# First attention of a four-layer kernel: the top-32 mask as a penalty inside an open sum, exponential on eviction

**Trace summary.** The page is one execution under the profiler, slowest core; times in us unless marked ns, Lnnn a source line. Parts: engine busy times, 40 slices in busy tenths (PEclk is TensorE's granted clock), DMA queues, the critical chain, the costliest instruction groups (busy, mean ns, idle before and its releaser), DMA issues.

```text
span 1085.1 us, 16827 instructions
## 1 busy us (share of the span) xinstructions
PE 936.6 (86%) x5726; PEld 711.1 (66%) x5726; DVE 651.1 (60%) x2792; ACT 485.5 (45%) x1191; POOL 248.5 (23%) x279
## 2 busy tenths in 40 slices
PE   3554558999999979899999999898997999987998
PEld 2222336999656649756565656687886888854896
DVE  3999994321666652268586866976606666156434
ACT  2564544433466545557566666431432414312321
POOL 5454660233000011210001300604114011012111
PEclk9777667999999998999999999999998999976999
DMA  8100000223000045840000000001102000001793
GB/s 263 44 1 2 1 1 20 79 79 107 1 1 2 1 134 174 289 182 2 1 1 1 2 1 2 1 1 58 59 1 78 1 20 21 1 29 61 239 337 102
DMA packets 30340, 64.99 MB, mean 60 GB/s; under 512 B 2728, under 2 KB 18992, under 8 KB 29360
## 3 DMA queue, kind: packets, MB, share of 16 engines
q1 hardware_dynamic: 28208, 59.69, 16.1%
q10 hardware_dynamic: 1024, 2.14, 0.6%
q0 software_dynamic: 1024, 2.10, 0.5%
HBM read 58.15 MB, written 5.77 MB: 59 GB/s over the span
## 4 chain that ended last, share of the span: by engine, by line
PE 59%; DVE 26%; ACT 5%; issue 4%; DMA 3%; POOL 2%; SPq 0%; POOLq 0%; DVEq 0%; ACTq 0%
PE ps L891 18%; PE ps L951 5%; PE ps L2060 5%; DVE a_w L647 4%; PE ps L1565 3%; PE ps L1533 3%; PE ps L1550 2%; ACT a_probs L1619 2%; PE ps L1470 2%; DVE a_top L644 2%; DVE a_top L651 2%; PE ps L1585 2%; DVE ps L1686 2%; PE ps L1206 2%; PE ps L1487 2%
## 5 line engine op out<-in xcount | busy, mean ns | idle before, releaser
L1619 ACT ACTIVATE a_probs<-ps,a_negmax 128x320 f32<-128x320 f32 x192 | 98.5, 525 | 56.7 <-DVE a_negmax L1686 28.6
L2072 ACT ACTIVATE f_h<-ps,vecs_sb 128x512 f32<-128x512 f32 x64 | 44.1, 689 | 92.2 <-PE ps L891 92.0
L1533 PE MATMUL ps<-a_k,a_q 64*128 64x320 f32 x384 | 69.6, 467 | 8.9 <-ACT a_probs L1619 8.3
L1686 DVE CUSTOM_DVE_ANT_0 ps<-ps,a_mask 128x320 f32<-128x320 f32 x128 | 58.8, 521 | 29.7 <-PE ps L1533 29.7
L1704 DVE TENSOR_SCALAR a_probs<-a_probs,a_sums 128x320 f32<-128x320 f32 x192 | 65.8, 385 | 3.4
L2177 DVE SCALAR_TENSOR_TENSOR x_res<-ps,r_comb,x_res 128x128 f32<-128x128 f32 x64 | 18.0, 343 | 76.0 <-PE ps L2060 76.0
L1550 PE MATMUL ps<-consts_sb,a_probs 128*128 128x128 f32 x384 | 58.5, 282 | 3.9 <-ACT a_probsT L1627 3.2
L1627 ACT ACTIVATE a_probsT<-ps 128x512 f32<-128x512 f32 x96 | 52.4, 609 | 20.6 <-PE ps L1552 20.6
L951 PEld LDWEIGHTS ps<-wf_sb,f_h 128*128 128x128 f32 x512 | 59.5, 192 | 1.3
L951 PE MATMUL ps<-wf_sb,f_h 128*128 128x128 f32 x512 | 59.9, 276 | 0.0
L1550 PEld LDWEIGHTS ps<-consts_sb,a_probs 128*128 128x128 f32 x384 | 43.7, 143 | 24.7 <-ACT a_probsT L1627 17.2
(11 more groups left out here) (314 smaller groups left out, 2359.1 us busy)
## 6 DMA issues: line engine op xcount, KB each, us to landing
wf_sb<-wf_dram SPq DMA_DIRECT2D x24, 512.0 KB, 3.6
ws_sb<-wf_dram SPq DMA_DIRECT2D x16, 768.0 KB, 5.8
ws_sb<-wf_dram SPq DMA_DIRECT2D x22, 514.0 KB, 5.8
ws_sb<-ws_dram SPq DMA_DIRECT2D x4, 1024.0 KB, 5.7
wa_sb<-wf_dram SPq DMA_DIRECT2D x5, 768.0 KB, 4.4
routed_y<-wf_sb SPq DMA_DIRECT2D x8, 256.0 KB, 5.2
ws_sb<-ws_dram SPq DMA_DIRECT2D x4, 512.0 KB, 6.1
routed_x<-f_w_high SPq DMA_DIRECT2D x2, 704.0 KB, 11.7
```

The source lines that it names most:

```text
L1533: k.nc.tensor.matmul(k.ps[:, m, 0:self.KEYS], k.aq[64 * hh:64 * hh + 64, j, qt * P:(qt + 1) * P], self.keys(hh, j), start=True, stop=True) ...
L1619: k.nc.scalar.activation(k.ap[:, slot, :], k.ps[:, m, 0:self.KEYS], ACT.Exp, bias=k.anm[:, slot:slot + 1], scale=1.0 if self.layer == 1 el ...
L1686: v.tensor_tensor_reduce(sc, sc, mask, -1.0, -NEG, ALU.add, ALU.min, k.anm[:, slot + hh:slot + hh + 1]).then_inc(self.s_mx, 1)
L2072: m = a(k.h[:, half, f, :], src, ACT.Gelu, bias=v("up_b", 4 * FC, e * FC + f), scale=1.0)
```

**Old kernel.**

| what | before |
|---|---|
| time, median of 3 runs (range) | 1084.38 us (1083.7 to 1087.22) |
| the profiled execution: its time, its span | 1086.9 us, 1085.1 us |
| busy over the span: PE, DVE, ACT, POOL | 86%, 60%, 45%, 23% |
| chain that ended last, by engine | PE 59%, DVE 26%, ACT 5% |
| 50 to 150 us of the span (tiles of the attention): DVE busy | 98.27 of 100 us |
| same stretch: PE, ACT, POOL busy | 56.33, 52.90, 59.97 us |
| same stretch: granted TensorE clock, in five parts of 20 us | 0.70, 0.90, 0.59, 0.76, 0.65 |
| exponentials of the attention, L601, x128 | 31.4 us busy, 333 ns each |
| masks on VectorE, L662, x16 | 10.9 us busy, 684 ns each |
| scaled negative maximum, L641, x8 | 3.9 us busy, 482 ns each |
| eviction of four transposed blocks on ScalarE, L613, x16 | 9.7 us busy, 608 ns each |

**Computes.**

```python
scores = jnp.einsum('bhsd,bhnd->bhsn', Q, K) / SCALE
k = min(TOP_K, N)                                   # 32 of 64
topk_scores, topk_indices = jax.lax.top_k(scores, k)
sparse_weights = jax.nn.softmax(topk_scores, axis=-1)
sel_V = jnp.take_along_axis(V[:, :, None, :, :], topk_indices[..., None], axis=3)
context = jnp.einsum('bhsk,bhskd->bhsd', sparse_weights, sel_V)
```

**Modification.** The exponential moves behind the transposition. ScalarE now writes scores minus maximum (Identity with a bias) where it wrote exponentials. TensorE transposes these by a product with the identity into a sum that is left open, ScalarE turns the key counts into an excess (Relu, 16 new instructions), TensorE adds to the open sum the excess times -2^15 (16 new products), and ScalarE evicts the sum through Exp. The VectorE masks (`dve_probsT`, 16) and the scaled maximum (8) are gone. The order of several engines is changed: the eviction of a tile's second group stands on ScalarE behind the 16 shifts of the tile two further on, and in the last tile the attention's ScalarE work stands ahead of the router's exponential and of the Gelu table load.

```diff
+        gp.tensor_scalar(k.far16[:, :], const(k, "ident"), Attention0.FAR, None, ALU.mult)
...
-    def pe_exps(self, pe, i, g):
+    def pe_shifted(self, pe, i, g):
         k, n, tt = self.k, 2 * i + g, i % TB
         wait(pe, self.s_e, i + 1)
-        wait(pe, self.s_re, 3 * n)
+        wait(pe, self.s_p, n)
         for j in range(4):
-            mm = k.nc.tensor.transpose(k.ps[:, self.EXB, j * P:(j + 1) * P], k.ex[:, tt, 8 * g + 2 * j:8 * g + 2 * j + 2, :], const(k, "ident"))
-        mm.then_inc(self.s_pt, 1)
+            k.nc.tensor.matmul(k.ps[:, self.EXB, j * P:(j + 1) * P], k.ex[:, tt, 8 * g + 2 * j:8 * g + 2 * j + 2, :], const(k, "ident"),
+                               start=(j == 0), stop=False)
...
+    def pe_penalty(self, pe, i, g):
+        k, n = self.k, 2 * i + g
+        wait(pe, self.s_re, 3 * n + 3)
+        k.nc.tensor.matmul(k.ps[:, self.EXB, :], k.far16[:, :], k.excess16[:, g, :], start=False, stop=True).then_inc(self.s_pt, 1)
...
-            a = k.nc.scalar.activation(k.ex[:, tt, h, :], k.sc[:, tt, h, :], ACT.Exp, scale=self.scale,
-                                       bias=k.nb[:, tt, h:h + 1])
+            a = k.nc.scalar.activation(k.ex[:, tt, h, :], k.sc[:, tt, h, :], ACT.Identity, scale=1.0,
+                                       bias=k.nm[:, tt, h:h + 1])
...
+    def act_excess(self, act, i, g):
+
+        k, n = self.k, 2 * i + g
         act.wait_ge(self.s_pt, 4 * n + 3)
+        k.nc.scalar.activation(k.excess16[:, g, :], k.ps[:, self.SUMB, :], ACT.Relu, bias=k.limit[:, :], scale=1.0).then_inc(self.s_re, 1)
+
+    def act_exps(self, act, i, g):
+        k, n = self.k, 2 * i + g
+        act.wait_ge(self.s_pt, 4 * n + 4)
         wait(act, self.s_pv, i // TB)
-        k.nc.scalar.activation(self.group(i, g), self.four(self.EXB), ACT.Copy).then_inc(self.s_re, 1)
+        k.nc.scalar.activation(self.group(i, g), self.four(self.EXB), ACT.Exp, scale=self.scale).then_inc(self.s_p, 1)
...
-        dve.wait_ge(s_top, base + 1)
-        v.tensor_scalar(k.nb[:, tt, :], k.nm[:, tt, :], self.scale, None, ALU.mult).then_inc(s_top, 1)
...
-    def dve_probsT(self, dve, i, g):
-        n, probT = 2 * i + g, self.group(i, g)
-        dve.wait_ge(self.s_pt, 4 * n + 4)
-        dve.wait_ge(self.s_re, 3 * n + 3)
-        self.k.nc.vector.scalar_tensor_tensor(probT, self.four(self.SUMB), TOPK - N + 0.5, probT,
-                                              ALU.is_le, ALU.mult).then_inc(self.s_p, 1)
...
@@ act_program, the loop over the tiles and what follows it
-        a0.act_exps(act, i)
+        a0.act_shift(act, i)
+        if i > 1:
+            a0.act_exps(act, i - 2, 1)
...
+            a0.act_excess(act, i - 1, 0)
             a0.act_compared(act, i - 1, 1)
+            a0.act_exps(act, i - 1, 0)
         if second and b:
             a0.act_out(act, b - 1)
+        if i:
+            a0.act_excess(act, i - 1, 1)
     norm.act(act, N_F0, 1)
     split.act(act, 0, N_F0)
+    last = a0.TILES - 1
+    a0.act_exps(act, last - 1, 1)
+    a0.act_compared(act, last, 0)
+    a0.act_excess(act, last, 0)
+    a0.act_compared(act, last, 1)
+    a0.act_exps(act, last, 0)
+    a0.act_excess(act, last, 1)
+    a0.act_exps(act, last, 1)
     rt.act(act, 0, 0)
     load_table(k, ACT.Gelu)
-    a0.act_compared(act, a0.TILES - 1, 0)
-    a0.act_compared(act, a0.TILES - 1, 1)
```

More of the change, by code:

```diff
@@ L139, in pool @@
         pool.memset(k.all16[:, :], 1.0)
+        pool.memset(k.limit[:, :], float(N - TOPK))
     def pool_ranks(self, pool):
@@ L470 @@
     LISTS = 2 * H0
-    NEGMAX, TOP8, CUT, TOP16, LEAST, PER = 2, 2 + LISTS, 2 + 2 * LISTS, 2 + 3 * LISTS, 3 + 3 * LISTS, 4 + 3 * LISTS
+    NEGMAX, TOP8, CUT, TOP16, LEAST, PER = 1, 1 + LISTS, 1 + 2 * LISTS, 1 + 3 * LISTS, 2 + 3 * LISTS, 3 + 3 * LISTS
+    FAR = -2.0 ** 15
     TILES = B * TB
@@ L530, in pe_compared @@
         wait(pe, self.s_cmp, 4 * i + 2 * g + 2)
-        wait(pe, self.s_re, 3 * n)
+        if n:
+            wait(pe, self.s_re, 3 * n - 1)
         if n == 0:
@@ L554, in pe_counts @@
         wait(pe, self.s_re, 3 * n + 2)
-        wait(pe, self.s_p, n)
         k.nc.tensor.matmul(k.ps[:, self.SUMB, :], k.count16[:, 0:P], k.geT[:, g, :], start=True, stop=False)
         k.nc.tensor.matmul(k.ps[:, self.SUMB, :], k.count16[:, P:2 * P], k.gtT[:, g, :], start=False, stop=True).then_inc(self.s_pt, 1)
+    def pe_penalty(self, pe, i, g):
+        k, n = self.k, 2 * i + g
+        wait(pe, self.s_re, 3 * n + 3)
+        k.nc.tensor.matmul(k.ps[:, self.EXB, :], k.far16[:, :], k.excess16[:, g, :], start=False, stop=True).then_inc(self.s_pt, 1)
     def pe_pv(self, pe, b):
@@ L593, in act_scores, with act_shift @@
         k.nc.scalar.activation(k.nsc[:, :, :], scores[:, :, self.PAIR:N], ACT.Copy, scale=-1.0).then_inc(self.s_se, 1)
-    def act_exps(self, act, i):
+    def act_shift(self, act, i):
         k, tt = self.k, i % TB
@@ L2258, in allocate @@
         k.least = s0("a0_least", [P, H0, 16])
-        k.thr, k.nm, k.nb = (s0(f"a0_{n}", [P, TB, H0]) for n in ("threshold", "negmax", "nb"))
+        k.thr, k.nm = (s0(f"a0_{n}", [P, TB, H0]) for n in ("threshold", "negmax"))
+        k.limit, k.excess16 = s0("a0_limit", [P, 1]), s0("a0_excess", [P, 2, 4 * P], BF16)
+        k.far16 = s0("a0_far", [P, P], BF16)
         k.count = s0("a0_count_f", [P, 2 * P])
@@ L2341, in pe_program @@
             a0.pe_compared(pe, i - 1, 0)
-            a0.pe_exps(pe, i - 1, 0)
+            a0.pe_shifted(pe, i - 1, 0)
             a0.pe_counts(pe, i - 1, 0)
@@ L2351, in pe_program @@
         else:
+            a0.pe_penalty(pe, i - 1, 0)
             a0.pe_compared(pe, i - 1, 1)
-            a0.pe_exps(pe, i - 1, 1)
             a0.pe_counts(pe, i - 1, 1)
+            a0.pe_shifted(pe, i - 1, 1)
         if second and b:
             a0.pe_out(pe, b - 1)
+        if i:
+            a0.pe_penalty(pe, i - 1, 1)
     a0.scores_read(pe)
@@ L2361, in pe_program @@
     a0.pe_compared(pe, last, 0)
-    a0.pe_exps(pe, last, 0)
-    f0.pe_up(pe, 0, (0,))
+    a0.pe_shifted(pe, last, 0)
     a0.pe_counts(pe, last, 0)
     a0.pe_compared(pe, last, 1)
+    f0.pe_up(pe, 0, (0,))
+    a0.pe_penalty(pe, last, 0)
+    a0.pe_counts(pe, last, 1)
     f0.pe_up(pe, 0, (1,))
-    a0.pe_exps(pe, last, 1)
-    a0.pe_counts(pe, last, 1)
+    a0.pe_shifted(pe, last, 1)
+    a0.pe_penalty(pe, last, 1)
     rt.read(pe, 0, 0)
@@ L2662, in dve_program @@
         next(lists)
-        if i > 1:
-            a0.dve_probsT(dve, i - 2, 1)
         next(lists)
@@ L2671, in dve_program @@
             a0.dve_ctx(dve, b - 1)
-        if i:
-            a0.dve_probsT(dve, i - 1, 0)
         if i == a0.TILES - 2:
@@ L2683, in dve_program @@
     a0.dve_compare_last(dve)
-    a0.dve_probsT(dve, last - 1, 1)
     split.dve(dve, 0, N_F0)
     rt.dve(dve, 0, 0, 2)
-    a0.dve_probsT(dve, last, 0)
-    a0.dve_probsT(dve, last, 1)
     a0.dve_ctx(dve, B - 1)
```

**Estimate beforehand.** VectorE was taken to bound the first attention from about 25 to 164 us, TensorE from about 166 us. 11.4 - 3.0 + 1.0 = 9.4 us off 1084.4 gave 1075.0 us, range 1070.5 to 1080.5.

**Outcome.** New time over old: 1.0116, so slower.

The changed kernel took 1097.08 us (median of 4 runs, 1091.33 to 1105.23) against 1084.04 us (1081.5 to 1087.22) for the kernel before: ratio 1.0116, 95% interval 1.0073 to 1.0159. It is slower by 1.2%, where 1075.0 us was forecast. The profiled execution took 1105.23 us with a span of 1103.4 us, the longest of the four, so its trace shows somewhat more than the median's loss (18.3 us of span).

What follows compares the result with a forecast made beforehand.

Steps and rivals of the forecast that it cites:

- Removed from the chain: 11.4 us: VectorE in the first attention: 15 of 16 masks off the chain, 9.8 us, and eight scaled maxima, 1.6 us.
- Given back: 3.0 us: Attention tiles: VectorE waits 1.0 us in tiles four and six, some 0.5 in the second, 0.5 allowed for the others.
- ScalarE was busy for only 53 of 100 us: ScalarE in the attention: its 16 more evictions of about 0.6 us were set against this busy time; order costs instead.
- The delay that was counted: Fourth tile: value product behind 16 shifts and an eviction, 4.4 us later; 1.0 us wait in fourth and sixth tiles.
- The tail: Behind the last tile: evictions skip router and table load, two more round-trip steps, Gelu later; 1 us of gain.
- The rival that was named, table loads for Relu: ScalarE tiles: two 1.28 us loads per Relu, 41 us, half hidden by slack, near 1095 us; chance of slower 0.06.

**Why the prediction was wrong.**

The main cause of the 13 us of loss: taking the mask off VectorE put two more round trips between ScalarE and TensorE into every tile, counts to excess on ScalarE and back to a penalty on TensorE, once for each group of heads, in programs of fixed order, where the penalty held up what stood behind it and the next tile's shifts stood behind the last one. With these 32 instructions left out (the mask with them) and everything else kept, the kernel took 1078.66 us, ratio 0.9954 (0.9939 to 0.9969) to the kernel before, where the changed kernel had 1.0116 (1.0073 to 1.0159). With the instructions kept and two of the places of the round trips changed, it took 1084.85 us, ratio 1.0018 (0.9989 to 1.0046); with the eviction through Exp moved as well, ahead of the 16 shifts, 1077.58 us, ratio 0.9952 (0.9922 to 0.9981). So most of the cost was not the work of the round trips but where they stood. What their work costs in the better order no run shows, as they were left out only in the changed kernel's order.

- **"Removed from the chain: 11.4 us" was right as a size of VectorE's work and a little high for its chain.** VectorE's busy time fell by 11.7 us over the span, by 8.4 us from the lists of the second tile to the last threshold. Two masks, not one as the prediction had it, lay in the TensorE tail (at 170.29 and 174.24 us, behind waits of 1.80 and 3.25 us). A tile's VectorE work fell from 15.66 to 14.36 us where nothing made it wait, 1.3 us a tile. It comes through only where VectorE still sets the pace; in the kernel with the order changed about half of it does (0.5% of the time, 5 us), VectorE there waiting 4.9 us for scores.

- **"Given back: 3.0 us" is the step that failed.** It counted one delay, the value product behind 16 shifts and an eviction, in three tiles, and took 0.5 us for all else. The two new round trips were priced only behind the last tile, not in the seven others. In the fourth tile 2.7 us lie between the end of the score products and the next compared transposes (94.71 to 97.40: the two copies of the scores, the excess, the penalty); in the kernel before TensorE went on to these transposes without a wait (84.48). Another 1.7 us lie at the end of the tile (104.38 to 106.04: the copy of the output projection, the excess, the penalty), ahead of the next tile's shifts. Tile lengths, from lists to lists, were 20.4, 20.9, 19.7 and 20.9 us from the fourth to the seventh tile, against 17.8, 15.7, 17.8 and 16.7 before. What was given back was 26.9 us of waits of VectorE from the lists of the second tile to the last threshold, 17.7 us for scores and 9.2 us for the value product, where it had not waited.

- **The delay that was counted is real, but it has a second way to VectorE.** The value product started 4.58 us idle behind the eviction, at 85.75, 4.5 us after the shifts began at 81.29, as the sum had it. The sum followed it only to the next scores. VectorE's reciprocal needs it too: in the fourth tile before, the product was done at 79.6 us and the reciprocal started at 84.28 without a wait, a slack of some 4.7 us; after, it waited 3.17 us. Either cause alone nearly fitted into such slack: with the eviction moved ahead of the shifts this wait is gone, and with the round trips left out it is 2.7 us in three tiles. The eviction moved alone gave 6 us (1090.37 us, ratio 1.0059 with 1.003 to 1.0087), more than the 2.0 us counted for this in the fourth and sixth tiles.

- **"ScalarE was busy for only 53 of 100 us" was no argument.** It was busy for 49.6 of 100 us in the slower kernel. What bound was neither engine's load but the sequence of the two: in the fourth tile ScalarE sat idle for 4.27 us ahead of the compared transposes' evictions, and TensorE for 4.58 us ahead of the value product.

- **The fp32 products were not seen at all,** and turned out small. The prediction took the transposition as unchanged; it is 128 matrix instructions instead of 64 and 14.3 us more of TensorE's busy time. Rounding the shifted scores to bf16, which cut that by 17.9 us, gave 1093.88 us, ratio 1.0105 (1.0071 to 1.0139), no measurable gain over the changed kernel's 1097.08 us.

- **The single places.** Two moves, penalty and excess ahead of the output projection and the first group's penalty behind the second group's compared transposes, gave 1084.85 us (ratio 1.0018); the first of them alone 1094.55 us (1.0101). So the first group's penalty, at which TensorE waited for the scores' copies and the excess before it could start the second group's transposes, was the costliest place of the two, some 0.8% of the time (1.0101 less 1.0018), if the two moves add up. No run has that move by itself.

- **The tail was about right.** From the last threshold to the last reciprocal it took 16.35 us before and 15.88 after, a gain of 0.5, and from the threshold to the end of the span 0.9, where 1 us was forecast.

- **The rival that was named, table loads for Relu, did not occur.** Had Relu and Exp needed different function tables, each of the 16 Relus would have brought two loads. ScalarE loaded 12 tables in both kernels, and none in the tiles. The Trainium skill (ScalarE: Activation LUTs, "Table sets: the hidden batching unit") lists relu in the set of exp, and the trace agrees. The strongest way to slower was another one, and the rows that would have shown it were there: TensorE waited 18.7 us for the evictions of the compared transposes from 42 to 165 us in the kernel before. That was the kind of wait to which two more per tile were added.

What stays open is how much of the loss, and of the gain from the order, is the clock's. The value product of 32 instructions took 3.6 us at a granted clock of 0.50 in the changed kernel and 1.9 us at 1.00 with the three moves. The clock granted from 50 to 150 us was 0.72 before, 0.65 in the changed kernel, 0.77 with the three moves, 0.75 with the two of the round trips and 0.76 without the penalties. Only the eviction moved alone parts the two: its 0.6% came at 0.64, so without a higher clock. In the other kernels that were clearly faster than the changed one, shorter waits and a higher clock came together, and no run separates them.

**What to carry to other kernels.**

When work moves from the busiest engine to two idler ones, add up the round trips it makes between them, one by one, in the order in which each engine's program takes them, and set that sum against the busiest engine's new length; the busy shares (53 and 50 of 100 us for ScalarE) did not show it here. In a program of fixed order an instruction that waits for a fresh result from another engine should stand behind all that is ready without it: here two such moves were worth 1.0% of the time, while 17.9 us less of TensorE's busy time gave nothing that could be measured. A product that several engines wait for is followed to each of them: the value product was late for TensorE's next scores and for VectorE's reciprocal. A kernel that is slower after such a move is worth a second look at the order before the idea is dropped.

**What the runs showed of the hardware.**

- A 128x128 fp32 block transposed with the transpose instruction is one matrix instruction, and as a product with the identity two: 64 against 128 instructions, 12.4 against 26.7 us busy. The Trainium skill (TensorE: Matmul & The Clock Gate, "Terms") has the transpose mode as 4 times faster for FP32. Four blocks took 0.61 us transposed (before, at 84.93 us) and 1.13 us as products (changed, at 120.15 us), both at a granted clock of 1.00 and with the neighbouring bf16 group of four at 0.39 us; the trace shows a factor of about 2 here.
- Relu with a bias column from PSUM to bf16 took 688 ns for 128x512, the plain copy to bf16 of the same size 589 to 592 ns, and Exp to fp32 589 ns against 608 ns for the copy it replaced: on this eviction the exponential cost nothing over a copy.
- The granted TensorE clock over the value product did not follow from the idling just ahead of it: 0.50 after 4.58 us (changed), 0.50 after 0.69 us (eviction moved alone), 1.00 after 0.69 us (all three moves). In the last two TensorE had run at 0.50 in the 2 us ahead of that idling.
